# The reciprocal root of the norms' variance: from ScalarE's square root to Newton steps on VectorE

### What is the reference?

```python
def _layernorm(x, axis=-1, eps=1e-05):
    m = jnp.mean(x, axis=axis, keepdims=True)
    v = jnp.var(x, axis=axis, keepdims=True)
    return (x - m) / jnp.sqrt(v + eps)

x = x + _layernorm(_L0_attn_ref(_layernorm(x), ...))  # causal attention, 16 heads of 8
x = x + _layernorm(_L0_ffn_ref(_layernorm(x), ...))   # 16 experts, top 2, and a shared one
x = x + _layernorm(_L1_attn_ref(_layernorm(x), ...))  # attention without a mask
x = x + _layernorm(_L1_ffn_ref(_layernorm(x), ...))   # three blocks, each with a norm of its own inside
```

### Which lines change?

The square root on ScalarE, its two semaphores and its places between the exponentials go. VectorE adds epsilon to the variance, takes a first guess of the reciprocal root from the bits of the number, and does three Newton steps of three operations, each waiting for the one before.

```diff
         class Norm:
             def __init__(s, name):
-                s.chain = signal(f"{name}_chain", RT + 7)
-                s.var_ready = signal(f"{name}_var")
-                s.sd_ready = signal(f"{name}_sd")
+                s.chain = signal(f"{name}_chain", RT + 10 + 3 * ROOT_STEPS)
...
-            def deviation(act, nm, it):
-
-                act.wait_ge(nm.var_ready.handle, nm.var_ready.at(it, 1))
-                act.activation(sd[:], var[:], ACT.Sqrt, bias=eps_col[:]).then_inc(nm.sd_ready.handle, 1)
-
             def norm(act, nm, it, src, dst):
 
-                deviation(act, nm, it)
                 act.wait_ge(nm.chain.handle, nm.chain.at(it + 1, 0))
...
                         if kt == TURN and not last:
                             maxima_copy(p + 1, (u + 1) % 2)
-                        if (p, kt) in norms:
-                            deviation(act, norms[p, kt], 0)
...
-                link(dve.tensor_scalar(v1[:], m2[:], 1.0 / D, None, ALU.mult))
+                link(dve.tensor_scalar(v1[:], m2[:], 1.0 / D, EPS, ALU.mult, ALU.add))
                 link(dve.tensor_tensor(mdif[:], mdif[:], mdif[:], ALU.mult))
                 linked()
-                dve.scalar_tensor_tensor(var[:], mdif[:], 0.25, v1[:], ALU.mult, ALU.add).then_inc(nm.var_ready.handle, 1)
-                dve.wait_ge(nm.sd_ready.handle, nm.sd_ready.at(it, 1))
-                link(dve.reciprocal(rstd[:], sd[:]))
+                link(dve.scalar_tensor_tensor(var[:], mdif[:], 0.25, v1[:], ALU.mult, ALU.add))
                 linked()
+                link(dve.tensor_scalar(halved[:], var[:].bitcast(i32), 1, None, ALU.logical_shift_right))
+                link(dve.tensor_scalar(m2[:], var[:], -0.5, None, ALU.mult))
+                linked()
+                link(dve.tensor_scalar(rstd[:].bitcast(i32), halved[:], -1.0, ROOT_BITS, ALU.mult, ALU.add))
+                linked()
+                for _ in range(ROOT_STEPS):
+                    link(dve.tensor_tensor(v1[:], rstd[:], rstd[:], ALU.mult))
+                    linked()
+                    link(dve.tensor_tensor(v1[:], v1[:], m2[:], ALU.mult))
+                    linked()
+                    link(dve.scalar_tensor_tensor(rstd[:], v1[:], 1.5, rstd[:], ALU.add, ALU.mult))
+                    linked()
                 link(dve.scalar_tensor_tensor(nmr[:], msum[:], -0.5, rstd[:], ALU.mult, ALU.mult))
                 linked()
```

More of the change, by code:

```diff
@@ L45 @@
 EPS = 1e-5
+ROOT_BITS = float(0x5F3759DF)
+ROOT_STEPS = 3
 NEG = -3.0e38
@@ L113, in stack_kernel @@
         st = sb("st", [P, RT, 6])
-        msum, mdif, m2, v1, var, sd, rstd, nmr = (
-            sb(n, [P, RT]) for n in ("msum", "mdif", "m2", "v1", "var", "sd", "rstd", "nmr"))
+        msum, mdif, m2, v1, var, rstd, nmr = (
+            sb(n, [P, RT]) for n in ("msum", "mdif", "m2", "v1", "var", "rstd", "nmr"))
+        halved = sb("halved", [P, RT], i32)
         bears_act = sb("bears_act", [P, 1])
@@ L668, in values_copy, with attention_exp @@
                     .then_inc(sem.handle, 1)
-            def attention_exp(act, at, norms):
+            def attention_exp(act, at):
                 def maxima_copy(n, s):
@@ L743, in _ @@
             act.activation(bias_mean[:], bank[7][:, 2 * P:2 * P + NB], ACT.Copy).then_inc(ffn_t_copied.handle, 1)
-            attention_exp(act, at1, {(PAIRS - 2, 3): pj1.norm, (PAIRS - 1, 3): nM})
+            attention_exp(act, at1)
             for it in range(ROUNDS):
@@ L779, in _ @@
                     last.then_inc(s_first.handle, 1)
-            attention_exp(act, at2, {(PAIRS - 2, 3): pj2.norm, (PAIRS - 1, 3): nF})
+            attention_exp(act, at2)
             for it in range(ROUNDS):
```

### What did one profiled run look like?

How to read it: one execution, slowest core, us unless ns; L and a number is a source line. 1 busy time by engine, 2 the same in 40 slices (tenths; PEclk the granted TensorE clock), 3 DMA queues, 4 the chain that set the end, 5 groups by cost and what they waited for, 6 DMA issues and landing times. The chain is left out here.

```text
span 1764.9 us, 37023 instructions
## 1 busy us (share of the span) xinstructions
PE 1499.3 (85%) x14368; PEld 613.8 (35%) x14376; DVE 1345.6 (76%) x1941; ACT 1160.4 (66%) x2324; POOL 313.5 (18%) x672
## 2 busy tenths in 40 slices
PE   3479999999999798569955899999999999998655
PEld 2245555555554443334430222222222222313323
DVE  4758888888885445744477899999999999934766
ACT  4428888888886222432240899999999999865353
POOL 4402232222221000200020021121211212210000
PEclk9659999999997899769975899999999999957878
DMA  4331111111210100230004011110110111001000
GB/s 95 116 100 35 40 42 37 36 40 47 60 48 6 51 0 1 35 65 9 1 14 59 13 33 26 27 32 24 32 28 25 45 37 42 23 4 51 24 0 24
DMA packets 103315, 62.90 MB, mean 36 GB/s; under 512 B 73408, under 2 KB 79632, under 8 KB 103152
## 3 DMA queue, kind: packets, MB, share of 16 engines
q1 hardware_dynamic: 91760, 52.73, 11.8%
q0 software_dynamic: 9808, 6.66, 1.9%
q10 hardware_dynamic: 1584, 1.26, 0.3%
HBM read 39.84 MB, written 19.92 MB: 34 GB/s over the span
## 5 line engine op out<-in xcount | busy, mean ns | idle before, releaser
L928 DVE TENSOR_REDUCE negm<-wide 128x1 f32<-128x1024 f32 (+3 forms) x896 | 942.2, 1107 | 108.8 <-PE wide L1118 81.0
L686 ACT ACTIVATE Pr<-bank 128x512 f32<-128x512 f32 (+3 forms) x1792 | 895.0, 554 | 134.1 <-PE bank L1170 67.0
L1192 PE MATMUL bank<-Pr,Vop 128*32 128x256 f32 (+1 forms) x6912 | 561.9, 386 | 25.7 <-ACT cst L694 25.5
L1138 PE MATMUL wide<-Kop,Qop 48*128 48x512 bf16 (+3 forms) x1792 | 527.1, 373 | 46.6 <-DVE negm L928 39.3
L1170 PE MATMUL bank<-Qop,Kop 51*128 51x512 bf16 (+3 forms) x1984 | 548.4, 350 | 18.7 <-ACT Pr L686 11.6
L1170 PEld LDWEIGHTS bank<-Qop,Kop 51*128 51x128 bf16 x1984 | 139.3, 94 | 353.4 <-ACT Pr L686 273.0
L1192 PEld LDWEIGHTS bank<-Pr,Vop 128*32 128x32 f32 x6912 | 143.8, 109 | 271.2 <-issue 135.1
L571 POOL DMA_DIRECT2D ctxT<-cst x256 | 140.2, 560 | 188.3 <-ACT cst L694 186.8
L1138 PEld LDWEIGHTS wide<-Kop,Qop 48*128 48x128 bf16 x1792 | 118.8, 94 | 91.7 <-DVE negm L928 65.7
L541 POOL TENSOR_TENSOR mp<-negm,nought 128x16 bf16<-128x16 f32 x64 | 13.8, 215 | 722.5 <-DVE negm L928 722.5
L1118 PE MATMUL bank<-corner,corner_eye 64*128 64x64 bf16 x1024 | 110.2, 192 | 0.0
(11 more groups left out here) (214 smaller groups left out, 1413.6 us busy)
## 6 DMA issues: line engine op xcount, KB each, us to landing
ctxT<-cst POOLq DMA_DIRECT2D x256, 18.0 KB, 2.1
scr_0q<-parts SPq DMA_DIRECT2D x4, 768.0 KB, 3.9
scr_0k<-parts SPq DMA_DIRECT2D x4, 768.0 KB, 5.3
Qop<-scr_0q SPq DMA_DIRECT2D x64, 48.0 KB
Kop<-scr_0k SPq DMA_DIRECT2D x64, 48.0 KB
parts<-ctxT SPq DMA_DIRECT2D x12, 256.0 KB, 3.3
parts<-rden SPq DMA_DIRECT2D x12, 256.0 KB, 3.5
scr_1q<-parts SPq DMA_DIRECT2D x64, 48.0 KB, 2.2
```

Source lines behind the costliest of these rows:

```text
L686: act.activation(by_head(Pr[kt % 4])[:, a, c:c + n], at.bank[e][:, 0:n], ACT.Exp)\
L928: dve.tensor_reduce(negm[u % 2][:, heads[0]:heads[-1] + 1, qt], src, AX.X, ALU.max, negate=True)\
L1138: last = pe.matmul(w[:, 0:m], Qop[u][rows, tok(qt)], Kop[u][rows, c:c + m], start=True, stop=not diag)
L1192: last = pe.matmul(pv[32 * k:32 * k + 32, lo * P:hi * P], Vop[u][:, kt, a, :], by_head(Pr[kt % 4])[:, a, c:c + (hi - lo) * P], start=kt == ...
```

### How fast was the old version?

| what | value |
|---|---|
| time, median of 3 (lowest, highest) | 1766.75 us (1762.44, 1767.39) |
| the profiled execution: time, span | 1766.75 us, 1764.9 us |
| busy: TensorE, VectorE, ScalarE, GpSimd | 1499.3, 1345.6, 1160.4, 313.5 us |
| mean granted TensorE clock | 0.90 |
| square roots `sd`, ScalarE, 16 | 5.0 us busy, 310 ns each |
| table loads ahead of them, 10 | 12.8 us busy, 1283 ns each |
| table loads ahead of exponentials, 6 | 7.7 us busy |
| idle time of VectorE before the reciprocal, 16 | 20.2 us |
| sums of the last pair copied out by ScalarE, attention 1 and 2 | start 573.79 us, 1597.84 us |

### What was expected?

The prediction saw a serial chain of small steps in exposed norms and a TensorE stall with halved clock behind the attentions. Costs of 21.5 us minus 32 us gained made it about 10 us faster: 1756 us, range 1745 to 1784.

### What happened to the run time?

The kernel needs nearly the same time, 0.28% less.

| | before | changed |
|---|---|---|
| median of 20 runs | 1765.32 us | 1760.13 us |
| lowest to highest | 1759.96 to 1768.0 us | 1749.28 to 1765.92 us |
| ratio of the changed kernel to the one before | | 0.9972 (95% interval 0.9961 to 0.9983) |
| profiled execution | 1766.75 us, mean clock 0.90 | 1749.28 us, mean clock 0.918 |

The kernel is 0.28% faster, about 5 us of 1765. The traced execution of the changed kernel is its fastest of 20; a trace nearer the median comes with the experiments.

What follows compares the result with a forecast made beforehand.

Steps and rivals of the forecast that it cites:

- The price of the longer chain: Twelve exposed norms: eleven handovers of about 0.21 us and one extra operation, some 2.6 us; 1.77 us more each, 21 us.
- no table load lay in the gap: Exposed norms, var to nmr: 0.84 us today with only 0.38 us of waiting on ScalarE, so no table load there.
- The stall and the clock behind it: Norms behind attention: table loads stall TensorE 2.50 us, clock then 0.50; without them about 20 us plus 2 and 10 back.
- the first attention ... gives about 10: End of the first attention, from about 550 to 573.8 us: about 10 us saved without the stall.
- I expect the clock to hold: Last head pairs of both attentions: without the stall the granted clock stays at 1.00 instead of falling to 0.50.
- The returning table load: Feed-forward stage: one Sqrt table load on ScalarE comes back, costing about 0.5 us.
- The strongest counter-case: Ends of both attentions: clock falls even without the stall, some 5 us back against 21.5, 1783 us; slower had chance 0.28.

### Why was the prediction right in its mechanism and too large in its sum?

The main cause: two table loads and a square root in the middle of the exponentials kept TensorE waiting 2.08 us in the first attention and 2.50 us in the second, and its clock fell from 2.4 to 1.2 GHz for the rest of each attention. Without them the last pairs of the second attention took 30.35 us instead of 52.98, and those of the first 21.70 or 26.87 us instead of 31.82, so the two traced executions of the changed kernel won 32.75 and 27.61 us there. The twelve exposed norms, those that nothing hides, gave 21.0 us of it back.

- **The price of the longer chain held.** The forecast was 1.77 us more for each exposed norm, 21 us for twelve. The trace has 1.75 us at every one of them (1.54 to 3.29 us from the first small operation to nmr), so 21.0 us. The forecast counted eleven handovers of 0.21 us and one further operation, which would be 2.5 us rather than its 2.6; the trace has twelve handovers and 0.08 us for the further operation, 2.58 us, so the count was one short and the total was right. With square roots that nobody reads put back among the exponentials, and with them the stalls, the chain's cost stood alone: 1.14% above the kernel before, 20.1 us. By the Trainium skill's "VectorE: DVE Perf Modes", section "The TRN2 errata — SBUF-src ops pay a fixed extra latency per instruction", a float32 addition of two tensors takes (N+151)/0.96 ns, an estimate of 174 ns for 16 elements. The trace agrees: its float32 multiplications of two tensors took 175 ns.
- **That no table load lay in the gap held too.** In the exposed norms ScalarE had loaded the root's table while it waited for VectorE. VectorE's wait for the root was 0.38 us in all twelve, with a load in six of them and without, so the six loads of 1.28 us that vanished bought nothing there.
- **The stall and the clock behind it held.** The forecast was that the clock stays up without the stall. With Newton steps behind the attentions only, the kernel took 1734.26 us, 28.6 us less than before, where the forecast for this part was 32. The four square roots that nobody reads took the changed kernel from 0.9972 to 1.0114 of the time before, about 25 us, and the clock back to 0.50. The Trainium skill's "TensorE: Matmul & The Clock Gate", section "HAM oscillation — how this bites in real kernels", tells of a kernel whose matmuls wait some 3 to 5 us for DMA, time after time, and start at the lower clock behind each wait. The trace agrees on the fall, behind shorter waits: 1.00 ahead of a gap of 2.50 us, 0.50 behind it for 47 us.
- **What failed is the size of one term: "the first attention ... gives about 10".** It gave 10.1 us (31.82 to 21.70) in the fastest execution, but 4.95 us (to 26.87) in another execution of the same kernel, of 1763.25 us, where the clock fell to 0.50 behind two short waits (0.41 and 0.62 us) without any stall of that length. So "I expect the clock to hold" was right for the second attention in all three traces without the loads (two of the changed kernel, one with Newton steps behind the attentions only), and for the first in two of them. The fastest execution is no typical one: the other 19 took 1755.70 us or more, at mean clocks of 0.907 to 0.915 against its 0.918. In which stage each of them lost is not on record.
- **What the sum left out: the clock elsewhere moves too.** In the execution of 1763.25 us the way from the first attention to the second is 14.9 us longer than before, where six exposed norms at 1.75 us explain 10.5. The other 4.4 us lie in the expert stages; in the second of them the mean clock was 0.89, against 0.91 in the fastest execution. In the feed-forward stage the fastest execution won about 6 us (1.0 us longer than before with four longer norms, 7.0 us; mean clock 0.97 in its first round, where it was 0.89 before), the other nothing (7.3 us longer). Against the trace of the kernel before the two executions are 17.5 and 3.5 us faster; the medians differ by 5.2 us, where 10 were forecast. The outcome held likeliest, faster by over 0.3% (chance 0.57), was just missed at 0.28%.
- **The returning table load** for the square root of the feed-forward stage (0.5 us forecast) is there, six loads instead of five; its own cost was not separated.

The strongest counter-case, that the clock falls anyway in both attentions and the time is 1783 us, did not come; but in the first attention of the execution of 1763.25 us the clock did fall anyway. That the kernel took 1783.58 us with the loads put back has another reason, the stalls. Why one execution keeps its clock in the first attention and another, with the same operations and waits, does not, stays open. So does the lower clock in the expert stages: the longer norms alone do not explain it, as two other traces with the same norms (the fastest execution, and the one with square roots that nobody reads) are only 10.36 and 10.05 us longer there.

### What carries over to other kernels?

Look for the longest wait of TensorE and read the granted clock on both sides of it: a stall of 2.5 us cost 22.6 us here, itself and a second pair of loads in the last pair (0.77 us of waiting) included, because what followed ran at half rate. A chain of small dependent VectorE operations (128x16 values here) costs its count times 0.21 us wherever nothing hides it, so move a function off ScalarE only where ScalarE is wanted. Here that means Newton steps behind the attentions and the square root everywhere else, which took 1734.26 us (0.9838 of the kernel before) against 1760.13 us (0.9972) with Newton steps in every norm.

### What did the runs show of the hardware that was not expected?

- Behind the stall in the second attention of the kernel before, TensorE was busy for the whole of the 30 us from 1551 to 1581 us, and its clock stayed at 0.50, to the end of the attention after about 47 us. The same work ran at 1.00 in the changed kernel, busy for 10.00 of 10 us as well, with 95 matmuls where the other had 52.
- A table load took 1.283 us each time, and where the next activation had nothing else to wait for, it began at most 0.02 us later (loads, root and second load in 2.9 us). The Trainium skill's "ScalarE: Activation LUTs", section "What ACT_TABLE_LOAD costs", has the same 1283 ns and a drain that makes some 2.66 us of each switch. Two switches would be 5.3 us by it, as an estimate; the trace shows 2.6 us, and the measurement decides.
- A shift and an integer multiply-add on 128x16 values took VectorE 174 and 175 ns, as the float32 operations did.
- The changed kernel took 1749.28 to 1765.92 us in 20 runs, with a mean granted clock of 0.918 to 0.907; the kernel before spread over 8 us only.
